# Tiles of two sizes in both mixtures of experts, and an accumulating scatter onto one row per token

### What does this kernel compute?

```python
# block 0: softmax attention of 16 heads; mixture of 8 experts, inner width 352
scores = softmax(xt @ router_w); weights, idx = top_k(scores, 2)
h  = gelu(xt @ w1[e]) * (xt @ v1[e]);  y_e = h @ w2[e]
out = sum_k weights[:, k] * y[idx[:, k]] + bias
# block 1: causal linear attention; mixture of 8 experts, inner width 512
h = gelu(xf @ Wi[e] + bi[e]) * sigmoid(xf @ Wg[e] + bg[e])
r = xf + (h @ Wo[e] + bo[e])
y_e = (r - mean(r)) * rsqrt(var(r) + 1e-12) * gamma[e] + beta[e]
out = sum_k c[:, k] * y[idx[:, k]]       # c: the top-2 probabilities, normalised
```

### Which lines change?

Both mixtures get 16 tiles of 512 rows and 7 of 256 (9984 slots for 11776); an expert's last rows go to a half tile where that is enough. The half tiles are worked on in places 4, 7, 10, ... 22 of the order. Routing computes two kinds of tile counts and a jump for the rows behind an expert's full tiles. `token_y` becomes one array for each mixture, with one row per token; it is filled at the start from the sync queue (with the bias for block 0, zeros for block 1), and the scatters add onto it. A tile's scatters begin when those of the tile before have landed. The combine loads one row per token and adds nothing.

```diff
-TILES = 23
+HALF_TILE = TILE // 2
+FULL_TILES = 16
+HALF_TILES = 7
+TILES = FULL_TILES + HALF_TILES
+SLOTS = FULL_TILES * TILE + HALF_TILES * HALF_TILE
...
+    full, small = iter(range(FULL_TILES)), iter(range(FULL_TILES, TILES))
+    ORDER = [next(small) if i >= 4 and (i - 4) % 3 == 0 else next(full) for i in range(TILES)]
+    TQ = [(4 if n < FULL_TILES else 2) for n in ORDER]
...
+        def begin_sums(eng):
+
+            for L, row in enumerate((fbias_bc, zero_row)):
+                eng.dma_start(token_y[L][TOKEN_ROW:TOKEN_ROW + TOKENS, :].rearrange("(p a) d -> p a d", p=P),
+                              spread(row[:, :], 1, [P, TOKENS // P, D])).then_inc(ld_b, 16)
...
             sp.wait_ge(ks_const, GROUPS)
+            begin_sums(sp)
             steps(sp, attend)
...
-                def scatter(i, r, part=range(4)):
+                def scatter(i, r, part):
                     if 0 in part:
                         pool.wait_ge(ids_now_set[L], i + 1)
+                        if i >= 1:
+                            pool.wait_ge(y_stored[L][1 - r], stored_until(i, 1 - r))
...
-                            out=token_y, out_offset=bass.IndirectOffsetOnAxis(ap=ids_now[:, r, q:q + 1], axis=0),
-                            in_=ysb[:, r, q, :], in_offset=None).then_inc(y_stored[L][r], 16)
+                            out=token_y[L], out_offset=bass.IndirectOffsetOnAxis(ap=ids_now[:, r, q:q + 1], axis=0),
+                            in_=ysb[:, r, q, :], in_offset=None, compute_op=ALU.add).then_inc(y_stored[L][r], 16)
...
+            pool.wait_ge(ld_b, 16 * (N_B + 2))
             experts(0)
...
-                        split3(pe, ps[0:M, bank + 2 * par, :], wu[:, r, 0, c], wu[:, r, 1, c],
-                               gT_hi[:, r, :], gT_lo[:, r, :]).then_inc(done[L], 1)
+                        N = TQ[i] * P
+                        split3(pe, ps[0:M, bank + 2 * par, 0:N], wu[:, r, 0, c], wu[:, r, 1, c],
+                               gT_hi[:, r, 0:N], gT_lo[:, r, 0:N]).then_inc(done[L], 1)
...
-                dve.tensor_tensor(zg[:, r, :, :], yg[:, b % 4, 0, :, :], yg[:, b % 4, 1, :, :], ALU.add
-                                  ).then_inc(z_ready[L], 1)
```

More of the change, by code:

```diff
@@ L243, in build @@
         take(LOADS_AT)
-        yg = take(4, 2, QT, D)
-        zg = take(2, QT, D)
+        yg = take(SEQS, QT, D)
         sg = take(2, QT, D)
@@ L282, in build @@
         y_stored = [[sem(f"y_stored{L}{r}") for r in range(2)] for L in range(2)]
-        gathered = [sem(f"gathered{n}") for n in range(4)]
-        z_ready, silu_set, x_set = two("z_ready"), two("silu_set"), two("x_set")
+        gathered = [sem(f"gathered{n}") for n in range(SEQS)]
+        silu_set, x_set = two("silu_set"), two("x_set")
         rows_weighted, gated_set = sem("rows_weighted"), sem("gated_set")
@@ L586, in load_outputs @@
                 for r in range(2):
[L587 to L591, removed]
+                    sp.wait_ge(y_stored[L][r], stored_until(TILES, r))
+                for b in range(0, SEQS, 2):
+                    load_output(sp, L, b)
             def store_out(b):
@@ L636, in _ @@
             fill(causal[:, :], 1.0)
-            fill(before8[:, :, :], 1.0)
+            fill(before9[:, :, :], 1.0)
             fill(half[:, :], -0.5)
@@ L825, in rows_of_tile @@
                     pool.wait_ge(ids_set[L], i + 1)
[L826 to L829, removed]
-                def scatter(i, r, part=range(4)):
+                    if i >= 2:
+                        pool.wait_ge(y_stored[L][r], stored_until(i, r))
+                    pool.tensor_copy(ids_now[:, r, 0:TQ[i]], ids[:, i, 0:TQ[i]]).then_inc(ids_now_set[L], 1)
+                def scatter(i, r, part):
                     if 0 in part:
                         pool.wait_ge(ids_now_set[L], i + 1)
+                        if i >= 1:
+                            pool.wait_ge(y_stored[L][1 - r], stored_until(i, 1 - r))
                     if L == 0:
@@ L848, in rows @@
                         rows_of_tile(i, r)
-                        scatter(i, r)
+                        scatter(i, r, range(TQ[i]))
                     rows(0, 0)
@@ L857, in experts @@
                     rows_of_tile(TILES - 2, 1)
-                    scatter(TILES - 2, 1, range(2))
+                    scatter(TILES - 2, 1, parts(TILES - 2)[0])
                     rows_of_tile(TILES - 1, 0)
-                    scatter(TILES - 2, 1, range(2, 4))
-                    scatter(TILES - 1, 0)
+                    scatter(TILES - 2, 1, parts(TILES - 2)[1])
+                    scatter(TILES - 1, 0, range(TQ[TILES - 1]))
                     return
@@ L870, in tile @@
                         rows_of_tile(i - 2, r)
-                        scatter(i - 2, r, range(2))
+                        scatter(i - 2, r, parts(i - 2)[0])
                     root(i - 1, 1 - r)
                     if rows:
-                        scatter(i - 2, r, range(2, 4))
+                        scatter(i - 2, r, parts(i - 2)[1])
                 add_bias(0, 0, 0)
@@ L883, in experts @@
                 rows_of_tile(TILES - 2, 1)
-                scatter(TILES - 2, 1, range(2))
+                scatter(TILES - 2, 1, parts(TILES - 2)[0])
                 rows_of_tile(TILES - 1, 0)
                 root(TILES - 1, 0)
-                scatter(TILES - 2, 1, range(2, 4))
-                for q in range(4):
+                scatter(TILES - 2, 1, parts(TILES - 2)[1])
+                for q in range(TQ[TILES - 1]):
                     scatter(TILES - 1, 0, (q,))
@@ L997, in positions @@
                 pe.matmul(ps[:, pbank, :], ones64[:, :], carry[:, :, :].rearrange("p c e -> p (c e)"),
-                          start=False, stop=True).then_inc(pos_mm[L], 1)
+                          start=False, stop=True).then_inc(pos_mm, 1)
             def attend(u, g, b, now):
@@ L1139, in turn @@
                         pe.wait_ge(glo_set[L], i)
-                    for q in range(4):
+                    for q in range(TQ[i]):
                         mm = pe.transpose(ps[:, 0, q * P:(q + 1) * P], xg[:, r, q, 0:D], ident[:, :])
@@ L1166, in down @@
                             pe.wait_ge(y_read[L], i - 1)
-                    for q in range(4):
+                    for q in range(TQ[i]):
                         mm = pe.matmul(ps[:, 5 + r, q * P:(q + 1) * P], hT[0:M, par, q * P:(q + 1) * P],
-                                       wdn[0:M, r, f, :], start=(f == 0 and q == 0), stop=(f == last and q == 3),
+                                       wdn[0:M, r, f, :], start=(f == 0 and q == 0), stop=(f == last and q == TQ[i] - 1),
                                        skip_group_check=True)
@@ L1378, in experts @@
                 if L == 1:
-                    weighted(TILES - 1, 0, range(4))
+                    weighted(TILES - 1, 0, range(TQ[TILES - 1]))
             def chunk(m, s, k, now):
@@ L1612, in first_tiles @@
             def first_tiles():
[L1614 to L1617, removed]
-                link(dve.tensor_reduce(first[:, :], cmp8[:, :, :], AX, ALU.add))
-                link(dve.tensor_scalar(off[:, :], first[:, :], float(TILE), None, ALU.mult))
@@ L1621, in tile_experts @@
-            def tile_experts():
-                N3 = [1, TILES, EXPERTS - 1]
-                link(dve.tensor_tensor(ecmp[:, :, :], spread(first[0:1, 1:EXPERTS], 1, N3),
-                                       spread(tile_no[:, :], 2, N3), ALU.is_le))
-                return dve.tensor_reduce(eidf[:, :], ecmp[:, :, :], AX, ALU.add)
+                E4, E9 = [P, 2, EXPERTS, EXPERTS], [P, 2, EXPERTS + 1, EXPERTS]
+                parts = cmp8[:, :, 0:EXPERTS, :]
+                link(dve.tensor_tensor(parts, off[:, :].unsqueeze(1).unsqueeze(3).to_broadcast(E4),
+                                       spread(thr[:, :, :], 2, E4), ALU.is_gt))
@@ new lines, in first_tiles @@
+                link(dve.tensor_reduce(ntile[:, :, :], parts, AX, ALU.add))
+                link(dve.tensor_tensor(ntile[:, 1, :], ntile[:, 1, :], ntile[:, 0, :], ALU.subtract))
+                link(dve.tensor_tensor(cmp8[:, :, :, :], spread(before9[:, :, :], 1, E9), spread(ntile[:, :, :], 2, E9),
+                                       ALU.mult))
+                link(dve.tensor_reduce(first[:, :, :], cmp8[:, :, :, :], AX, ALU.add))
+                at, all_odd = odd_at[:, EXPERTS:EXPERTS + 1], odd_at[:, EXPERTS + 1:EXPERTS + 2]
@@ new lines, in first_tiles @@
+                dve.tensor_scalar(at, first[:, 0, EXPERTS:EXPERTS + 1], float(FULL_TILES), float(TILE),
+                                  ALU.max, ALU.mult)
+                dve.tensor_scalar(full_rows[:, :], ntile[:, 0, :], float(TILE), None, ALU.mult)
+                dve.tensor_scalar(edge[:, 0, :], first[:, 0, :], float(TILE), None, ALU.mult)
+                link(dve.tensor_scalar(all_odd, first[:, 1, EXPERTS:EXPERTS + 1], float(EXPERTS), -float(HALF_TILE),
+                                       ALU.is_ge, ALU.mult))
```

(28 more changed lines are left out.)

199 lines of the change are left out of this document (119 added, 80 removed).

### What does the profiler show before the change?

One profiled execution on the slowest core, in us unless ns is written; L12 is line 12 of the kernel. 1 busy time (PEld: TensorE's weight loads), 2 busy tenths in 40 slices (PEclk: granted clock), 3 DMA queues, 4 the chain that ended last, 5 costly groups with the idle time before them and its releaser, 6 DMA issues. The chain is left out here.

```text
span 1088.8 us, 18065 instructions
## 1 busy us (share of the span) xinstructions
PE 966.4 (89%) x5608; PEld 629.9 (58%) x5608; DVE 850.3 (78%) x1910; ACT 619.3 (57%) x1248; POOL 571.6 (52%) x631
## 2 busy tenths in 40 slices
PE   5689999999999999989999954899996999999950
PEld 4443334343434434378888844755555888888850
DVE  7559988999999999245555548699993899999975
ACT  6118868787888878833333316333334676776652
POOL 7221588534543440015555546388781677777770
PEclk9559979999999999999999985699998999999985
DMA  6836656453553541236566634034313666766719
GB/s 208 306 105 200 195 158 209 121 165 112 170 181 120 171 134 51 87 102 196 183 206 193 193 106 123 22 110 134 87 44 93 193 211 206 224 216 211 222 54 236
DMA packets 121521, 170.37 MB, mean 156 GB/s; under 512 B 18801, under 2 KB 80594, under 8 KB 118354
## 3 DMA queue, kind: packets, MB, share of 16 engines
q1 hardware_dynamic: 94290, 110.94, 34.6%
q0 software_dynamic: 18688, 54.08, 14.6%
q10 hardware_dynamic: 8448, 4.20, 1.6%
HBM read 106.71 MB, written 63.76 MB: 157 GB/s over the span
## 5 line engine op out<-in xcount | busy, mean ns | idle before, releaser
L1667 DVE TENSOR_REDUCE nmax<-ps 128x1 f32<-128x512 f32 x512 | 324.6, 682 | 41.2 <-PE ps L1028 35.8
L1297 ACT ACTIVATE stage<-ps 128x512 f32<-128x512 f32 x512 | 274.3, 594 | 65.5 <-PE ps L1022 59.6
L841 POOL DMA_INDIRECT token_y<-stage,ids_now x184 | 181.7, 987 | 129.5 <-DVE stage L1723 57.5
L1028 PE MATMUL ps<-stage,stage 32*128 32x512 f32 x512 | 186.0, 511 | 15.1 <-DVE nmax L1667 13.9
L1022 PE MATMUL ps<-stage,stage 32*128 32x512 f32 x512 | 169.2, 486 | 8.5 <-ACT stage L1297 6.8
L797 POOL DMA_INDIRECT slots_x<-xn,pos x128 | 154.2, 1205 | 40.7 <-issue 39.6
L1168 PEld LDWEIGHTS ps<-stage,stage 128*128 128x128 f32 (+1 forms) x1288 | 164.8, 191 | 14.5 <-issue 2.8
L1168 PE MATMUL ps<-stage,stage 128*128 128x128 f32 (+1 forms) x1288 | 171.2, 276 | 2.0 <-issue 1.7
L1022 PEld LDWEIGHTS ps<-stage,stage 32*128 32x128 f32 x512 | 69.0, 183 | 151.3 <-ACT stage L1297 124.6
L324 PE MATMUL ps<-stage,stage 128*128 128x512 f32 x322 | 140.8, 437 | 3.6 <-issue 3.6
L1123 PE MATMUL ps<-stage,stage 128*32 128x512 f32 x1024 | 139.0, 615 | 0.0
(11 more groups left out here) (226 smaller groups left out, 1523.3 us busy)
## 6 DMA issues: line engine op xcount, KB each, us to landing
stage<-halves_w SPq DMA_DIRECT2D x23, 1024.0 KB
stage<-halves_w SPq DMA_DIRECT2D x23, 704.0 KB
stage<-slots_x SPq DMA_DIRECT2D x46, 260.0 KB
stage<-q_halves SPq DMA_DIRECT2D x32, 256.0 KB
halves_w<-stage POOLq DMA_DIRECT2D x16, 512.0 KB
k_halves<-stage SPq DMA_DIRECT2D x24, 256.0 KB
q_halves<-stage SPq DMA_DIRECT2D x24, 256.0 KB
stage<-k_halves SPq DMA_DIRECT2D x128, 48.0 KB
```

The source lines that it names most:

```text
L841: pool.indirect_dma_start(out=token_y, out_offset=bass.IndirectOffsetOnAxis(ap=ids_now[:, r, q:q + 1], axis=0), in_=ysb[:, r, q, :], in_of ...
L1028: pe.matmul(ps[:, (0, 1, 7)[bank_of(i)], :], head_rows(Qs, g2, j2)[:, t * P:(t + 1) * P], head_rows(Ks, g2, j2), start=True, stop=True).th ...
L1297: act.activation(probs[:, t % 2, j, :], ps[:, 2 + bank_of(i), :], ACT.Exp, scale=SCALE).then_inc(exp_set, 1)
L1667: dve.tensor_reduce(nmax[:, g % 2, at:at + 1], ps[:, (0, 1, 7)[bank_of(i)], :], AX, ALU.max, negate=True).then_inc(max_set, 1)
```

### How fast was the old version?

| | before |
|---|---|
| median of 3 runs (lowest, highest) | 1090.73 us (1087.44, 2976.46) |
| the profiled execution: time, span | 1090.55 us, 1088.8 us |
| PE (TensorE) busy | 966.4 us, 89% |
| DVE (VectorE) busy | 850.3 us, 78% |
| ACT (ScalarE) busy | 619.3 us, 57% |
| POOL (GpSimd) busy | 571.6 us, 52% |
| DMA | 170.37 MB, mean 156 GB/s |

### What did the forecast say?

Bounds: the slot-table fill at the start, TensorE in the two expert loops, DMA and VectorE in the two combines. Sum: 1090.7 + 12 + 5 + 2 - 18 - 9 - 5 = 1078 us, range 1045 to 1112 us.

### Did it help?

Slower: a run takes 8.1% more time than it did.

| | before | after |
|---|---|---|
| median, all runs | 1089.22 us (10 runs) | 1180.5 us (10 runs, 1174.69 to 1193.11) |
| ratio after/before | | 1.081, 95% interval 1.0768 to 1.0852 |
| span of the profiled execution | 1088.8 us | 1179.8 us |

The kernel became 8% slower. The page after: the span, the busy times, and the map in 40 slices of 29 us.

What follows compares the result with a forecast made beforehand.

Steps and rivals of the forecast that it cites:

- no sizable change: Whole kernel: time within 2% of before, chance 0.41.
- a gain: Whole kernel: faster by over 2%, chance 0.35.
- the chain in the first mixture: First mixture: GpSimd's four issues and a landing take 164 us in all against 165; 0, with +2 us put for disturbances.
- half a microsecond for the read-modify-write: First mixture's scatter chain: an estimated 0.5 us more per tile, in 7.9 us for a full tile and 5.4 for a half.
- The strongest way to the other side: First mixture: accumulating scatter lands 2 us later, 199 us instead of 165, kernel about 1115 us; slower by over 2%: 0.24.
- the chain fits under 9.5 us a tile: Second mixture: GpSimd's scatter chain, about 7.4 us a full tile, stays under the 9.5 us tile period.
- -18 us for half tiles: Second mixture: seven half tiles at about 7 us, bound by weights, save 2.5 us each.
- The shorter combine: Both combines: half of the loads and all eight 0.69 us additions go, -9 us at the end, -5 between the blocks.
- the stage between the blocks: Combine between the blocks: fewer loads and no additions, -5 us.
- The fill: Start: net 3.3 MB at the slot fill's rate are 11 us, taken as +12, standing before attention's loads.
- Routing: Longer routing: small chained VectorE operations added, twice, +5 us.

### Why was the prediction wrong?

The prediction was 1078 us, in a range of 1045 to 1112 us, with no sizable change the likeliest case and a gain second. The kernel took 1180.5 us for 1089.22 us: 8.1% slower (ratio 1.0768 to 1.0852).

**The main cause.** The results are added to DRAM by scatters that are slower to issue and must wait for one another. GpSimd needed 0.97 us for a plain scatter of 128 rows and needs 1.55 us for an accumulating one (1.86 us from one to the next for 1.26 us), and a tile's scatters begin when those of the tile before have landed, about 2.5 us behind the end of their issue. That makes 9.6 us for a full tile and 5.9 us for a half one, where the first mixture had brought a tile every 7.2 us. With the plain scatter put back and the order kept (which leaves out the sum), the kernel took 1112.8 us, 67.7 us less. With accumulation, order and fill all removed, and the two sizes of tiles kept, it took 1081.2 us, a ratio of 0.9946 to before: the accumulating scheme (addition, order, fill) makes all of the 91 us, and the tiles give a little back.

**The step that failed first: the chain in the first mixture.** The prediction named the right chain, four issues and a landing, and set 7.9 us for a full tile, with half a microsecond for the read-modify-write in the landing, and so 164 us against 165. The landing did not grow in this loop (the last one of the kernel did, from 2.29 to 3.29 us). The issue did, by 0.6 us, four times a tile. The mis-sized term is the issue: 1.26 us taken, 1.86 us measured. A chain that was meant to sit at the rate of the loop was 2.4 us over it. The strongest way to the other side had 9.4 us for a full tile, and 1115 us: nearly the right price in this loop, from the wrong place (the landing), and it was priced for this one loop only.

**Why both together cost more than their sum.** Order alone cost 4.0 us in the first mixture, and the long issue alone 2.1 us; both cost 33.1 us. Order alone makes a full tile's chain at most 4 x 1.27 + 2.6 = 7.7 us (three that follow each other closely in its trace take 6.9 to 7.3 us) and a half one's 5.1 us; the long issue alone 8.2 and 4.5 us in its trace. Averaged over the sixteen full and seven half tiles that is at most 6.9 us for the one and 7.1 us for the other, against 6.6 us a tile for the kernel with neither (152.6 us for 23 tiles); with both it is 16 x 9.6 + 7 x 5.9 = 195 us, or 8.5 us a tile. Averages just over the loop's own rate are mostly taken up by the buffers and the drain; 2 us a tile are not. That last step is argued from these numbers, not tried by itself.

**The second mixture.** The forecast said that the chain fits under 9.5 us a tile, and -18 us for half tiles; it came out as +20.9 us. Two things failed. The chain was priced without GpSimd's other work: there it also adds biases and takes roots between the scatters. VectorE waited 30.5 us for those roots (10.1 us with the plain scatter in order; the kernel before shows no such wait), and TensorE 36.0 us for VectorE. Order alone cost 8.8 us, the longer issue alone 9.0 us. And the half tiles gain nothing even with the plain scatter (217.5 us for 217.4, at a granted clock of 0.96 for 1.00): TensorE's busy time there fell by 20 us, as much as was forecast, and the time went into waits, the longest of its waits for DMA being for the rows of a full tile behind a half one (16.1 us in all). With the low halves of the gate and up weights left out from the third tile on, half of those bytes, the loop fell to 206.1 us. In the first mixture, where the forecast gave half tiles nothing beside the chain, they gained 12.6 us with the plain scatter (152.6 us for 165.2), which the chain then took.

**The drains.** The sum had no term for them. When the last gelu is done, GpSimd still has tiles to scatter: 25.4 us from the last gelu to the first load of results in both mixtures, for 10.6 and 16.5 us before. The shorter combine was forecast as -9 us at the end; from the first load to the end it is 16.3 us for 24.2, 7.9 us less. With the drain the end stage is +1.0 us, and the stage between the blocks, forecast as -5, is +18.5 us.

**The fill.** Forecast +12 us; the start grew by 25.6 us, of which 23.5 are the fill's, as the first exponential came at 84.2 us for 107.7 with the fill moved into attention. The prediction priced bytes at the rate of the slot fill; what happened is that nothing could start until the burst was over, as the loads of attention stood behind it: TensorE waited 23.8 us for one. Moved into attention in one go, the fill still won nothing clear of the noise. From the sync queue it kept TensorE waiting 9.6 us for a load, with the DMA engines full (share 0.96 to 1.03), and the granted clock fell from 1.00 to 0.50 of full speed, from 2.4 to 1.2 GHz; from ScalarE's queue its issue held ScalarE itself for 9.7 us. In sixteen pieces on the sync queue it cost nothing that attention's length shows (374.1 us, and 374.0 us without a fill), and the kernel took 1165.8 us.

**What held.** Routing: forecast +5, measured about +2 at the start and +3.9 in block 1; that it is the routing is the likeliest reading, not one tried by itself. The shorter combine, by 7.9 us for 9. And the loads of results in the last chain went.

**The order between scatters.** The Trainium skill, in "DMA: Bandwidth & Descriptors", Rules for kernel authors, says that an accumulating DMA reads its destination and writes it later, that another write landing in between is lost, and to wait for the earlier DMA's semaphore. The change's order is that rule. No run here left the order out on shared rows; with rows that no two scatters share and no order, the first mixture spanned 154.7 us where it spans 185.7 us with it. The fit that the Trainium skill gives in "DMA: Bandwidth & Descriptors", Anatomy of one DMA, for a DMA issued from GpSimd, 2.0 us and bytes over 436 thousand, makes an estimate of 2.15 us for 64 KB. The trace of before agrees, with a landing of 2.29 us for the last plain scatter; the last accumulating one took 3.29 us.

### What carries over to other kernels?

Before giving a scatter an addition, price the engine that issues it as a chain of its own, issue by issue, landing included, and set it against the loop's period in its tightest stage; two costs that each fit can fail together. Price the drain behind the loop too, where that chain is bare. Spread a bulk fill in pieces over a stage that has DMA time to spare. Before halving a tile whose weights stay whole, check the loads behind it: here that was worth 12.6 us in one loop and nothing in the other.

### What was unexpected of the hardware?

- An accumulating scatter of 128 rows of 512 bytes took GpSimd 1.55 us to issue, a plain one 0.97 us, in all kernels, also where nothing else was changed. The landing of the kernel's last one took 3.29 us for 2.29 us; in the first mixture a tile's scatters could still begin 2.5 us behind the last issue of the tile before.
- The small copy of row numbers on GpSimd right behind an accumulating scatter is recorded with 0.78 us, and with 0.20 us behind a plain one. It is not slower: it starts 0.98 us into the scatter's 1.55 us (at 570.93 us, in a scatter from 569.95 to 571.50 us) and ends 0.21 us after it.
- One burst of 4.2 MB in 512-byte rows held TensorE 9.6 us for a load when the sync queue issued it, and held ScalarE 9.7 us in the issue itself when ScalarE did; the granted clock fell behind it, to 0.50 and 0.55 over 10 us. Sixteen pieces of 256 KB did neither.
- The granted clock also fell to 0.50 for 20 us and more while TensorE was busy throughout (220 to 240 us with the late fill), and in a kernel without a fill two such stretches, with TensorE busy for 8.8 us or more of each 10, went with an attention 21 us longer than in one whose clock stayed at 1.00 (395.2 and 374.0 us).
